# Eight unread products, one transfer for the first rows, and a new order in a four-stage transformer block

## The chip, the cores and the metric

The kernel runs on one core of a Trainium2 chip. Five engines work side by side, each through its own list of instructions in order: TensorE (PE, products and transposes into the eight PSUM banks), VectorE (DVE), ScalarE (ACT), GpSimd (POOL) and SyncE (SP, which issues most transfers). They wait for each other by semaphores only. The metric is the device time of one execution in microseconds (us).

## The reference

`x` is 2048 rows of 128 numbers. Four stages follow each other, each on the layer norm of what the one before left, and each adds its result to `x`:

```python
x = x + attn_a(layernorm(x), Wqkv, Wproj, bproj)   # linear attention, 16 heads of 8
x = x + ffn(layernorm(x), W_fc, W_proj)
x = x + attn_b(layernorm(x), Wq, Wk, Wv)           # one head, rotary, causal (one step ahead)
x = x + ffn(layernorm(x), W_fc, W_proj)
```

`attn_a` takes q and k through `elu + 1`, forms one 8 x 8 matrix per head from all keys and values, and divides by q times the sum of the keys. `ffn` is `square(relu(x Wfc)) Wproj` to 512 and back, followed by five steps of a spiking neuron, whose spikes are counted (five comparisons of y with fixed levels). `attn_b` is a softmax over keys up to one behind the query.

## The kernel before

The rows lie in sixteen tiles of 128. A group is four tiles; the MLP works in eleven jobs (0 to 4 in the first ffn, of 2, 2, 4, 4, 4 tiles; 5 to 10 in the second, of 4, 4, 4, 2, 1, 1 tiles). All stages run as one stream: the order of the steps on each engine stands in a table, `PLAN`, with one list per engine, and a program walks through each list and sets the waits. A step is a word such as `turn-0-2` (norm 0, group 2).

The steps that the text names, with the engine and the line of their work:

- `stats-n-g` (DVE L824, L828): the statistics of norm n, group g; `rstd` (POOL L597, L601) makes the scale from them. `rx-g` (DVE L392) scales the rows of a group.
- `turn-n-g` (PE): four transposes of a group into a bank, L1112 for norm 0 (groups 0 and 1 from the rows as they came, 2 and 3 from the scaled ones of `rx`), L1124 for the other norms. `xa` copies them out for norm 0; `hi`, `lo` and `full` (ACT L701, DVE L872, ACT L711) split them into a rounded part and a rest for the others. All turns of norms 1 to 3 and all `f2` use bank MB (bank_m).
- `kp-g`, `qp-g` (PE L1139): keys and queries of a group in bank S0, S1, P0, P1; the queries of a group go into the bank that its keys had, once `phik-g` has been made. `ek`, `rk`, `eq`, `rq` (ACT or DVE) are the two halves of `elu + 1`, `phik`, `phiq` (DVE L891) their sum. `acc-g` (PE L1201) sums keys times values in bank H0; `kx`, `kd`, `ks`, `kxt`, `diag`, `fold`, `ksb` turn the sums into one matrix. `eT` and `den` give the denominators of the first two jobs, `z`, `rec` and `qn` those of the later ones and the division; `qT`, `pr`, `x1` finish the stage.
- `f1-j-m`, `relu`, `sq`, `f2-j-t`, `y`, `spike-j-k`, `xf` (PE L1080 to L1082 and L1245, ACT L738, DVE L960, L971): job j of an MLP.
- `qkv-g-t`, `cos`, `sin`, `rot`, `tqk`, `qk_hi`, `qk_lo` (ql and kl, DVE L1006), then for each row tile i `s-i-c`, `score_copy`, `e`, `pt-i-jg`, `pt_copy`, `pv-i-jg`, `row_sum`, `o-i`: the second attention. The banks S0 and S1 are used in turn by `qkv` and `s`, P0 and P1 by `pt` and `tqk`.

A product of `f1`, `qkv` and `s` is three products of rounded 32-bit numbers (L1080, L1081, L1082); all others take plain 32-bit numbers, which the trace shows as two instructions each.

Before its list PE does nine products of ones, which nobody reads:

```python
pe.wait_ge(warm, 1)
for _ in range(WARM_UP):
    nc.tensor.matmul(H0[:], ones[:, 0:P], ones[:], start=True, stop=True)
pe.wait_ge(id_in, 16)
```

SP brings the first group of rows in two transfers of two tiles, with a semaphore each (`x_half`, `x_in[0]`); the first `stats` does two tiles behind the first and two behind the second.

## Time and profile before

| | us |
|---|---|
| median of three runs (lowest to highest) | 188.29 (188.0 to 189.47) |
| the profiled execution | 189.29 |
| its span, first to last instruction | 187.5 |
| PE busy in it | 174.0 |
| DVE, ACT, POOL busy | 154.3, 106.4, 57.2 |

All times of the trace count from the start of the span; 1.8 us of the profiled execution lie outside of it. A PE row's length is the time of one product through the array, and products overlap, so the distance from one start to the next tells what one costs in a stream. The granted clock (PEclk) is the share of 2.4 GHz that TensorE got.

### The profile page before, as it was taken

How to read it: one execution, taken by the hardware profiler on the slowest of the kernel's cores; microseconds unless marked ns; L12 is line 12 of the kernel's file. 1: busy time of each engine (PE TensorE's matmuls, PEld its weight loads, DVE VectorE, ACT ScalarE, POOL GpSimd, SP SyncE). 2: the span in 40 equal slices, each digit the busy share in tenths (PEclk: the TensorE clock that was granted, in tenths of full speed). 3: DMA queues.
4: the chain of work that ended last, by engine and by line, in shares of the span. 5: the costliest groups of instructions: out<-in, count | busy, mean ns of one | idle time of the engine just before them, and what ended most of it. 6: DMA issues, size and time to landing. Idle time of an engine off the chain costs nothing.

```text
span 187.5 us, 3880 instructions
## 1 busy us (share of the span) xinstructions
PE 174.0 (93%) x1239; PEld 154.8 (83%) x1239; DVE 154.3 (82%) x469; ACT 106.4 (57%) x256; POOL 57.2 (31%) x79
## 2 busy tenths in 40 slices
PE   7969986999999999899999999999999999999970
PEld 2669955898968869778889998999989999999960
DVE  1886789888899999998989579786868567989994
ACT  2584761669285795758874890643547172563450
POOL 3655365459356460143110723000000000701110
PEclk9978999999999999999999999999999999999998
DMA  5990000000000301200000000000000000001041
GB/s 173 309 276 13 5 2 0 0 3 2 0 0 6 112 0 46 70 2 0 4 2 0 0 3 0 0 3 2 0 3 0 0 0 5 0 2 59 9 130 29
DMA packets 9841, 5.96 MB, mean 32 GB/s; under 512 B 463, under 2 KB 9438, under 8 KB 9822
## 3 DMA queue, kind: packets, MB, share of 16 engines
q1 hardware_dynamic: 9534, 5.46, 10.0%
q10 hardware_dynamic: 288, 0.26, 0.5%
q8 instruction: 10, 0.16, 0.3%
q14 instruction: 9, 0.07, 0.1%
HBM read 4.66 MB, written 1.05 MB: 30 GB/s over the span
## 4 chain that ended last, share of the span: by engine, by line
PE 65%; DVE 17%; issue 9%; ACT 4%; POOL 3%; DMA 1%; DVEq 0%; ACTq 0%; POOLq 0%
PE bank_o L1318 13%; PE bank_m L1245 11%; PE bank_p L1306 7%; PE bank_s L1080 5%; PE bank_s L1082 5%; PE bank_s L1081 5%; DVE spiked L960 4%; PE bank_h L1080 3%; PE bank_h L1082 2%; PE bank_h L1081 2%; PE bank_m L1124 2%; PE bank_p L1139 2%; PE bank_h L1201 2%; POOL rstd L601 2%; DVE phi L1036 1%
## 5 line engine op out<-in xcount | busy, mean ns | idle before, releaser
L1318 PE MATMUL bank_o<-vone,pt 128*128 128x128 f32 x272 | 35.4, 275 | 0.0
L1318 PEld LDWEIGHTS bank_o<-vone,pt 128*128 128x128 f32 x272 | 33.6, 192 | 0.9 <-ACT pt L808 0.4
L1245 PE MATMUL bank_m<-wd,hid 128*128 128x128 f32 x256 | 32.0, 277 | 1.0 <-DVE hid L999 0.9
L1245 PEld LDWEIGHTS bank_m<-wd,hid 128*128 128x128 f32 x256 | 30.2, 192 | 2.2 <-ACT hid L751 1.1
L799 ACT ACTIVATE phi<-phi,negm 128x1024 f32<-128x1024 f32 (+9 forms) x23 | 21.4, 931 | 17.1 <-DVE negm L1039 17.0
L738 ACT ACTIVATE relu<-bank_h 128x512 f32<-128x512 f32 (+2 forms) x44 | 20.7, 483 | 16.3 <-PE bank_h L1082 13.5
L638 POOL TENSOR_TENSOR hid<-relu 128x512 f32<-128x512 f32 (+2 forms) x9 | 9.1, 1013 | 56.9 <-ACT relu L738 56.9
L960 DVE SCALAR_TENSOR_TENSOR spiked<-y,spiked 128x512 bf16<-128x512 f32 (+2 forms) x44 | 25.0, 567 | 0.7
L1032 DVE TENSOR_SCALAR_CACHE_REDUCE phi<-bank_s 128x512 f32<-128x512 f32 (+2 forms) x27 | 16.9, 641 | 6.4 <-PE bank_s L1082 6.2
L1306 PE MATMUL bank_p<-id_sb,phi 128*128 128x128 f32 x136 | 20.1, 274 | 0.2 <-ACT phi L799 0.2
L808 ACT COPY pt<-bank_p 128x512 f32<-128x512 f32 (+3 forms) x24 | 12.0, 514 | 11.3 <-PE bank_p L1306 11.0
L1306 PEld LDWEIGHTS bank_p<-id_sb,phi 128*128 128x128 f32 x136 | 15.9, 141 | 2.4 <-ACT phi L799 1.2
L1080 PE MATMUL bank_s<-kh,qh 128*128 128x512 f32 (+3 forms) x43 | 17.2, 400 | 0.7 <-ACT vone L788 0.3
L824 DVE BATCH_NORM_STATS2 stat<-xs 128x6 f32<-128x128 f32 x64 | 14.2, 279 | 4.0 <-DMA xs<-in_x 3.9
L597 POOL TENSOR_SCALAR veps<-mom 128x4 f32<-128x4 f32 (+2 forms) x19 | 5.6, 293 | 37.0 <-DVE mom L828 36.9
L1080 PE MATMUL bank_h<-xh,wh 128*128 128x512 f32 (+1 forms) x36 | 14.8, 412 | 1.0 <-DVE xl L872 0.9
L1081 PE MATMUL bank_s<-kl,qh 128*128 128x512 f32 (+3 forms) x43 | 15.0, 349 | 0.0
L1082 PE MATMUL bank_s<-kh,ql 128*128 128x512 f32 (+3 forms) x43 | 15.0, 349 | 0.0
L1015 DVE COPY pt<-bank_p 128x512 f32<-128x512 f32 (+2 forms) x16 | 9.9, 618 | 4.0 <-PE bank_p L1306 3.8
L1082 PE MATMUL bank_h<-xh,wl 128*128 128x512 f32 (+1 forms) x36 | 12.9, 357 | 0.0
L1081 PE MATMUL bank_h<-xl,wh 128*128 128x512 f32 (+1 forms) x36 | 12.8, 356 | 0.0
L601 POOL TENSOR_TENSOR rstd<-veps,mone 128x4 f32<-128x4 f32 (+2 forms) x11 | 10.5, 958 | 0.9
(157 smaller groups left out, 361.9 us busy)
## 6 DMA issues: line engine op xcount, KB each, us to landing
cos_sb<-in_cos SPq DMA_DIRECT2D x4, 256.0 KB, 4.1
sin_sb<-in_sin SPq DMA_DIRECT2D x4, 256.0 KB, 4.9
xs<-in_x SPq DMA_DIRECT2D x3, 256.0 KB, 5.1
out_x<-xs SPq DMA_DIRECT2D x3, 256.0 KB, 2.4
mask_sb<-in_mask SPq DMA_DIRECT2D x1, 320.0 KB, 5.8
xs<-in_x SPq DMA_DIRECT2D x2, 128.0 KB, 3.2
w_fc_sb<-in_w_fc SPq DMA_DIRECT2D x1, 256.0 KB, 5.4
wd<-in_w_down SPq DMA_DIRECT2D x1, 256.0 KB, 5.4
```

Source lines behind the costliest of these rows:

```text
L601: nc.gpsimd.tensor_tensor(rstd[:, n, ts], veps[:, n, ts], (mone if n % 2 else mhalf)[:, 0:nt], ALU.pow).then_inc(rstd_ready[n], 1)
L738: nc.scalar.activation(relu[:, m % 2, 0:width], (H0, H1)[m % 2][:, 0:width], ACT.Relu).then_inc(relu_ready, 1)
L799: nc.scalar.activation(s[:, a:b], s[:, a:b], ACT.Exp, bias=negm[:, i:i + 1], scale=1.0, accum_out=psums[:, i, p:p + 1]).then_inc(e_ready, 1)
L824: last = nc.vector.bn_stats(stat[:, n, t, :], xs[:, t, :])
L960: nc.vector.scalar_tensor_tensor(out=total, in0=y_j, scalar=LEVELS[k], in1=total, op0=ALU.is_gt, op1=ALU.add).then_inc(spiked_ready[j % 2], 1)
L1032: nc.vector.tensor_scalar(scores[i % 2][:, a:b], bank, SCALE, MASKED, ALU.mult, ALU.max, accum_out=cmax[:, i, c:c + 1]).then_inc(sc_ready, 1)
L1080: nc.tensor.matmul(dst, sh, mh, start=True, stop=False)
L1081: nc.tensor.matmul(dst, sh, ml, start=False, stop=False)
L1082: return nc.tensor.matmul(dst, sl, mh, start=False, stop=True)
L1245: last = nc.tensor.matmul(MB[:, C * t:C * t + C], hid[:, j % 2, m, P * t:P * t + P], wd[:, m, :], start=(m == 0), stop=(m == M - 1))
L1306: last = nc.tensor.transpose(bank[:, P * b:P * b + P], scores[i % 2][:, k0:k0 + P], id_sb[:])
L1318: last = nc.tensor.matmul(O[:, C * (i % TG):C * (i % TG) + C], pt[:, n % 3, P * b:P * b + P], v[:, k, :], start=(k == 0), stop=(k == i))
```

## The change

Three things. Eight steps `warm` come into PE's list, each the product of ones of the start, three behind `kp-0` and five behind `kp-1`, ahead of `turn-0-2`. The first four tiles of rows come in one transfer; `x_half` goes, and the first `stats` does its four tiles behind it. And all four lists of `PLAN` are written anew: on PE steps with rounded products stand more often next to each other, and some steps change engines (`xa-2` and `rk-3` from DVE to ACT, `eT` and `rq-1` from ACT to DVE, `qn-1` from POOL to DVE, some squares, copies of pt and y). ACT has 193 steps for 183, DVE 260 for 267, POOL 43 for 46. Nothing else of the computation changes.

```diff
 PLAN = {
     "pe": """
-turn-0-0 centre-0 turn-0-1 kp-0 kp-1 turn-0-2 qp-0 kp-2 turn-0-3 acc-0 qp-1 kp-3 qp-2 acc-1 eT acc-2 acc-3 qp-3 ksb
+turn-0-0 centre-0 turn-0-1 kp-0 warm-0 warm-1 warm-2 kp-1 warm-3 warm-4 warm-5 warm-6 warm-7 qp-0 turn-0-2 acc-0 kp-2
...
         def scale_rows(eng, g):
             eng.wait_ge(rstd_ready[0], g + 1)
-            if g == 0:
-                eng.wait_ge(x_half, 16)
             eng.wait_ge(x_in[g], 16)
...
         def copy_weights(eng, copy, k):
             eng.wait_ge(centred[0], 1)
+            if k:
+                eng.wait_ge(*done["wa", 0])
...
-            for dst, src, arrived in ((xs[:, 0:2, :], x_t[:, 0:2, :], x_half), (xs[:, 2:TG, :], x_t[:, 2:TG, :], x_in[0])):
-                sp.dma_start(dst, src).then_inc(arrived, 16)
-            for g in range(1, G):
+            for g in range(G):
                 sp.dma_start(xs[:, TG * g:TG * g + TG, :], x_t[:, TG * g:TG * g + TG, :]).then_inc(x_in[g], 16)
...
                     t0, nt = NORM_JOBS[n][g]
-                    if (n, g) == (0, 0):
-                        dve.wait_ge(x_half, 16)
-                    else:
-                        rows_ready(dve, n, g)
+                    rows_ready(dve, n, g)
                     for t in range(t0, t0 + nt):
-                        if (n, t) == (0, 2):
-                            rows_ready(dve, n, g)
                         last = nc.vector.bn_stats(stat[:, n, t, :], xs[:, t, :])
...
             for step in plan["pe"]:
-                if step[0] == "centre":
+                if step[0] == "warm":
+                    nc.tensor.matmul(H0[:], ones[:, 0:P], ones[:], start=True, stop=True)
+                elif step[0] == "centre":
...
                     if g < UNSCALED:
-                        if g == 0:
-                            pe.wait_ge(x_half, 16)
                         pe.wait_ge(x_in[g], 16)
```

PE in the opening, from the first transposition on, before (L1112 are the transposes of norm 0, L1098 centre, L1139 kp and qp, L1201 acc):

```order
L1112 MATMUL bank_m<-id_sb,xs 128x128 x4
L1098 MATMUL bank_o<-hid,centre 128x384
L1112 MATMUL bank_h<-id_sb,xs 128x128 x4
L1139 MATMUL bank_s<-wa,xa 128x128 x8
L1112 MATMUL bank_m<-id_sb,vone 128x128 x4
L1139 MATMUL bank_s<-wa,xa 128x128 x4
L1139 MATMUL bank_p<-wa,xa 128x128 x4
L1112 MATMUL bank_h<-id_sb,vone 128x128 x4
L1201 MATMUL bank_h<-vone,phi 128x129 x4
```

The same place of PE now (lines are a few lower, L1086 are the new products):

```order
L1107 MATMUL bank_m<-id_sb,xs 128x128 x4
L1095 MATMUL bank_o<-hid,centre 128x384
L1107 MATMUL bank_h<-id_sb,xs 128x128 x4
L1134 MATMUL bank_s<-wa,xa 128x128 x4
L1086 MATMUL bank_h<-ones 128x512 x3
L1134 MATMUL bank_s<-wa,xa 128x128 x4
L1086 MATMUL bank_h<-ones 128x512 x5
L1134 MATMUL bank_s<-wa,xa 128x128 x4
L1107 MATMUL bank_m<-id_sb,vone 128x128 x4
L1196 MATMUL bank_h<-vone,phi 128x129 x4
L1134 MATMUL bank_p<-wa,xa 128x128 x4
L1107 MATMUL bank_h<-id_sb,vone 128x128 x4
```

The two groups of keys are apart, qp-0 has moved ahead of the third transposition, and acc-0 ahead of kp-2 and the fourth.

DVE ahead of the first product of the MLP, before (xl is lo-1-0; den and rec ahead of it are rec-3, as rec-2 stands in the three rows above these):

```order
L835 TENSOR_TENSOR wl<-bank_h,wh 128x512
L835 TENSOR_TENSOR wl<-bank_m,wh 128x384
L933 TENSOR_TENSOR xs<-bank_p,xs 128x256
L913 TENSOR_REDUCE den<-ebuf 128x64
L922 TENSOR_SCALAR den<-den 128x64
L926 RECIPROCAL rec<-den 128x64
L872 TENSOR_TENSOR xl<-bank_m,xh 128x256
L454 TENSOR_TENSOR rbuf<-phi,rec 128x512
L933 TENSOR_TENSOR xs<-bank_s,xs 128x256
```

The same place of DVE now:

```order
L456 TENSOR_TENSOR rbuf<-phi,rec 128x256
L830 TENSOR_TENSOR wl<-bank_h,wh 128x512
L830 TENSOR_TENSOR wl<-bank_m,wh 128x384
L928 TENSOR_TENSOR xs<-bank_p,xs 128x256
L908 TENSOR_REDUCE den<-ebuf 128x64
L917 TENSOR_SCALAR den<-den 128x64
L921 RECIPROCAL rec<-den 128x64
L867 TENSOR_TENSOR xl<-bank_m,xh 128x256
L928 TENSOR_TENSOR xs<-bank_s,xs 128x256
L908 TENSOR_REDUCE den<-ebuf 128x64
L917 TENSOR_SCALAR den<-den 128x64
L921 RECIPROCAL rec<-den 128x64
```

The first three den and rec rows are rec-2 now, which has come down past w_lo-1, w_lo-2 and x1-0; rec-3 stands behind lo-1-0; qn-1 is new on DVE.

DVE in the second attention, now, around score_copy-9-2 (the row with the mask of 258 columns; the xl ahead of it is lo-3-1, the stat rows stats-3-1, the pt row pt_copy-8-2):

```order
L1027 TENSOR_SCALAR phi,cmax<-bank_s 128x512
L1045 RECIPROCAL rsum<-psums 128x1
L1010 COPY pt<-bank_p 128x128
L867 TENSOR_TENSOR xl<-bank_m,xh 128x512
L819 BN_STATS stat<-xs 128x6 x4
L823 BN_AGGR mom<-stat 128x2 x4
L1031 ISA phi,cmax<-bank_s,mask_sb 128x258
L1031 ISA cmax 128x1
L1034 TENSOR_REDUCE negm<-cmax 128x1
```

The same place before:

```order
L1036 ISA phi,cmax<-bank_s,mask_sb 128x258
L1036 ISA cmax 128x1
L1039 TENSOR_REDUCE negm<-cmax 128x1
L824 BN_STATS stat<-xs 128x6 x4
L828 BN_AGGR mom<-stat 128x2 x4
L1015 COPY pt<-bank_p 128x128
L872 TENSOR_TENSOR xl<-bank_m,xh 128x512
L1015 COPY pt<-bank_p 128x512
L504 TENSOR_TENSOR rsin<-qk,sin_sb 128x1024
```

The statistics, the copy and lo-3-1 have moved from behind score_copy-9-2 to ahead of it.

## Rows read from the trace of the kernel before

**Rows 1.** The page's part 1, busy us, share of the span and instructions.
```profile
PE 174.0 (93%) x1239; PEld 154.8 (83%) x1239; DVE 154.3 (82%) x469; ACT 106.4 (57%) x256; POOL 57.2 (31%) x79
```

**Rows 2.** Waits of PE, whole span: waited for, us in total, times, longest.
```profile
PE bank_m L1112 <- DVE vone L392: 1.8, 1, 1.8
```

**Rows 3.** Table by 10 us: busy PE, PEld, DVE, ACT, POOL, granted clock.
```profile
70.00:80.00 10.00, 9.26 (x73) 8.33 (x74) 9.80 (x29) 6.14 (x17) 0.90 (x1) 1.00 0.18 54
...
140.00:150.00 10.00, 10.00 (x77) 9.44 (x76) 7.20 (x26) 4.45 (x9) 0.00 (x0) 1.00 0.01 2
```

**Rows 4.** The same table by microsecond, around the fall of the clock.
```profile
12.00:13.00 1.00, 1.00 (x8) 1.00 (x7) 1.00 (x3) 0.43 (x2) 0.00 (x0) 0.52 1.16 321
...
16.00:17.00 1.00, 1.00 (x12) 1.00 (x11) 0.94 (x2) 0.50 (x2) 0.00 (x0) 1.00 0.00 0
```

**Rows 5.** Chain of waits in the first 36 us: start, length, what.
```profile
11.57 1.63 PE bank_s L1139 x8
...
14.90 0.77 PE bank_h L1112 x4
...
16.56 0.89 PE bank_s L1139 x8
...
20.13 0.44 PE bank_o L1148 x4
```

**Rows 6.** Timeline of the opening, in brackets the idle time before and its releaser.
```profile
1.30 4.02 PE L1087 MATMUL bank_h<-ones 128*128 128x512 bf16 x9 [1.30 <-POOL ones L583]
...
3.35 0.48 DVE L824 BATCH_NORM_STATS2 stat<-xs 128x6 f32<-128x128 f32 x2 [2.46 <-DMA xs<-in_x]
...
5.09 0.49 DVE L824 BATCH_NORM_STATS2 stat<-xs 128x6 f32<-128x128 f32 x2 [1.26 <-DMA xs<-in_x]
...
7.03 2.02 PE L1139 MATMUL bank_s<-wa,xa 128*128 128x128 f32 x16
...
9.21 1.16 ACT L485 ACTIVATE ebuf<-bank_s,rstd 128x128 f32<-128x128 f32 x4
...
10.88 0.66 PE L1112 MATMUL bank_m<-id_sb,vone 128*128 128x128 f32 x4 [1.83 <-DVE vone L392]
```

**Rows 7.** Timeline, DVE's copy of the sums.
```profile
22.93 0.28 DVE L847 COPY kx<-bank_h 128x128 f32<-128x128 f32 x1
```

**Rows 8.** DMA issues of the page: count, KB each, median us to landing.
```profile
xs<-in_x SPq DMA_DIRECT2D x3, 256.0 KB, 5.1
```

**Rows 9.** Timeline of DVE and PE ahead of the MLP's first product.
```profile
28.63 0.41 DVE L933 TENSOR_TENSOR xs<-bank_p,xs 128x256 f32<-128x256 f32 x1
...
29.67 1.31 DVE L922 TENSOR_SCALAR den<-den 128x64 f32<-128x64 f32 x1
...
31.48 0.36 DVE L872 TENSOR_TENSOR xl<-bank_m,xh 128x256 fp32r<-128x256 f32 x1
...
31.99 0.36 PE L1080 MATMUL bank_h<-xh,wh 128*128 128x256 f32 x1 [0.88 <-DVE xl L872]
```

**Rows 10.** Timeline of PE at job 3, and DVE's kl of the third group.
```profile
56.64 0.41 PE L1080 MATMUL bank_s<-wh,xh 128*128 128x384 f32 x1 [0.45 <-ACT vone L788]
...
57.88 3.81 PE L1245 MATMUL bank_m<-wd,hid 128*128 128x128 f32 x32
...
95.30 0.69 DVE L1006 TENSOR_TENSOR kl<-bank_p,kh 128x512 fp32r<-128x512 f32 x1
```

**Rows 11.** Timeline of PE where transposes are followed by rounded products.
```profile
160.68 0.38 PE L1124 MATMUL bank_m<-id_sb,xs 128*128 128x128 f32 x2
160.82 0.48 PE L1080 MATMUL bank_s<-kh,qh 128*128 128x512 f32 x1
161.13 0.40 PE L1081 MATMUL bank_s<-kl,qh 128*128 128x512 f32 x1
161.36 0.39 PE L1082 MATMUL bank_s<-kh,ql 128*128 128x512 f32 x1
```

**Rows 12.** Timeline of DVE in the tail: the last update.
```profile
185.23 0.29 DVE L971 SCALAR_TENSOR_TENSOR xs<-spiked,xs 128x128 f32<-128x128 bf16 x1
```

More of the change, by code:

```diff
@@ L161 @@
-phiq-1 phiq-2 kd kx ks kxt rec-0 diag rec-1 phiq-3 rec-2 w_lo-1 w_lo-2 x1-0 rec-3 lo-1-0 qn-3 x1-1 sq-0-0 qT-2
-stats-1-0 lo-1-1 sq-0-3 x1-2 rec-4 sq-1-0 stats-1-1 x1-3 lo-1-2 stats-1-2 spike-0-0 sq-1-3 spike-0-1 spike-0-2 sq-2-0
-stats-1-3 spike-0-3 x1-4 y-1 spike-0-4 spike-1-0 spike-1-1 spike-1-2 spike-1-3 spike-1-4 xf-0 xf-1 sq-3-0 y-2
-stats-2-0 spike-2-0 lo-2-0 spike-2-1 stats-1-4 spike-2-2 lo-1-4 spike-2-3 spike-2-4 sin-0 cos-0 xf-2 rot-0-1 rot-0-0
-stats-2-1 lo-2-1 spike-3-0 spike-3-1 qk_lo-0-0 spike-3-2 qk_lo-0-1 spike-3-3 score_copy-0-0 cos-1 score_copy-1-0 sin-1
@@ L171 @@
-score_copy-9-2 stats-3-1 pt_copy-8-2 lo-3-1 pt_copy-9-0 sin-3 cos-3 rot-3-0 pt_copy-9-1 row_sum-8 o-8 score_copy-10-0
-score_copy-10-1 qk_lo-3-0 score_copy-10-2 qk_lo-3-1 row_sum-9 o-9 score_copy-11-0 score_copy-11-1 pt_copy-10-1
-score_copy-11-2 score_copy-11-3 row_sum-10 pt_copy-11-0 o-10 score_copy-12-0 score_copy-12-1 row_sum-11 sq-6-1
-pt_copy-11-1 score_copy-12-2 score_copy-12-3 sq-6-0 o-11 y-5 score_copy-13-0 score_copy-13-1 score_copy-13-2
-pt_copy-12-0 lo-3-2 score_copy-13-3 row_sum-12 pt_copy-12-2 sq-6-2 spike-5-0 stats-3-2 pt_copy-13-1 o-12
```

104 lines of the change are left out of this document (58 added, 46 removed).

## The prediction

> **What bounds the kernel now.** I read the page first: TensorE (PE) is busy for 174.0 of 187.5 us [rows 1]. Then the list of PE's waits and the table by stretch, to learn where the other 13 us lie. PE's waits are few and early: 1.8 us before the third transposition of the first norm [rows 2] and 0.9 us before the first product of the MLP [rows 9] are the longest behind the start and ahead of the tail. From 96 us on the list of PE's waits is empty until 177, and a stretch in there is busy 10.00 of 10 us [rows 3]. So the first half sets how late the dense half starts, and the dense half can only lose.
>
> The table by microsecond shows a second loss that no wait list has: the granted clock is 0.52 on the mean of the microsecond from 12 us, and 1.00 again in that from 16 [rows 4]. What PE did before it fell: it stood idle for 1.83 us up to 10.88, in wait for rx-2 [rows 6]. The chain of waits prices the low level (1.2 GHz against 2.4): eight products cost 1.63 us there and 0.89 after it, four transposes 0.77 against 0.44 [rows 5]. Two groups of eight (qp-0, kp-2) and one of transposes ran low: 2 x (1.63 - 0.89) + (0.77 - 0.44) = 1.8 us, all on the chain.
>
> **The eight products of ones.** They fill the idle 1.8 us: three behind kp-0, five behind kp-1. The nine at the start took 4.02 us, 0.43 each [rows 6]; products at the high level take about half of what they take at the low (0.89 to 1.63), so eight cost about 1.75 us high and 3.4 low. They read nothing that is late and nobody reads them, so they cost nothing while the step behind them waits anyway. It does: qp-0 needs the bank that phik-0 frees.
>
> I pass through the opening, with durations of [rows 5, 6]: eight products 0.89, four transposes 0.44, a full-width DVE pass 0.65, an ACT step of four pieces 1.16. PE: kp-0 from 7.03 to 7.9, ones to 8.55, kp-1 to 9.45, ones to 10.55. ACT ends ek-0 and rk-0 at 10.4 (in the other sequence, same sum) [rows 6]. DVE: phik-0 to 11.05, rx-2 11.7, rx-0 12.3, rx-3, rx-1, phik-1 14.6. PE: qp-0 11.1 to 12.0, turn-0-2 12.45, acc-0 13.35, kp-2 14.25, turn-0-3 14.7, qp-1 15.6, acc-1 16.5, kp-3 17.4, eT 17.85, qp-2 18.75, acc-2 19.65. acc-3 waits for phik-3, which is late on DVE behind rq-1 (ACT does xa-3 before eq-1): 19.85, so acc-3 ends at 20.75 and kx starts at 21.0. Before: 22.93 [rows 7]. So 1.9 us are gained, though turn-0-2 itself comes at 12.0 instead of 10.88, since phik-0 now stands ahead of rx-2 on DVE.
>
> **First rows in one transfer.** The halves let DVE do two of four bn_stats at 3.35 us; the other two start at 5.09, when the second half is there [rows 6]. With one transfer all four wait: 0.48 us of DVE work moves behind the landing. The landing is bounded by 3.3 (the first half) and 5.09 (the second); I take 5.0, since the same bytes stand ahead of it on the queue. PE does not see it, its warm-up lasts to about 5.2. The 0.48 us on the statistics are hidden in the pass above, because phik-0 (10.4) stands ahead of rx-2 on DVE, and the rstd that rx-2 waits for is late by less. If phik-0 were earlier they would show: 0.5 us at most. The page lists the three transfers of 256 KB of x at a median of 5.1 us to landing [rows 8], so a whole one need not come sooner. The Trainium skill, DMA: Bandwidth & Descriptors, section Anatomy of one DMA, gives each transfer a fixed cost of about 2 us, mostly the receipt, which favours one transfer; by it alone the rows would be there near 4 us (an estimate), and the sum would stay, as PE is still in its warm-up. No row here shows an end so early: the second half, issued half a microsecond behind the first, came 1.7 us behind it.
>
> **From kx to the first product of the MLP.** Before, x1-0 ran at 28.63 and then rec-3 stood on DVE ahead of lo-1-0: its steps hold DVE from there to 31.48, one of them for 1.31 us, and only then does lo-1-0 run, which the first product waits for so that it starts at 31.99 [rows 9]. Now rec-2 stands there, with its weighed queries ready. By hand: rec-1 24.6, qn-1 on DVE 25.0, w_lo 26.2. ACT: eq-3 to 23.1, the weight copies to 25.4, ksb 25.65, qT-0, fold 26.3; pr-0, x1-0 27.2; rec-2 1.45 us to 28.65, lo-1-0 29.05, first product 29.4 with the hops between engines. That is 2.6 us ahead of before, 0.7 more than at kx. A loss stands beside it: ksum's copy now waits behind the weight copies on ACT, so z-2 starts at 25.7 on POOL, and x1-2 gains only 0.9 us. PE has other work there.
>
> **The middle, to s-7-0.** The last wait of the chain before the dense half is kl of the third group, done at 96.0, then s-7-0 [rows 10]. DVE is the full engine there, busy 9.80 of 10 us in one stretch of it [rows 3]. Up to there its order holds 0.5 us more work than before, at their widths (rq-1, eT, qn-1, qn-4, y-0, sq-2-1 and qT-4 in; xa-2, rk-3, qT-2, four squares and a copy of pt out). The same pass, step by step, gives f2-3 at 54.9 against 57.88; some of it is the 0.45 us that PE waited at 56.64 for the first copy of qkv [rows 10], which stood behind hi-1-4 on ACT and now stands ahead of it. Then kl at 92.6: a gain of 3.4. A pass without any queueing is too kind over 60 us, so I carry 2.6, no more: this term is 0, bounds -0.8 (the pass) and +2.1 (DVE's load eats all but 0.5 of the gain).
>
> **Equal kinds together.** Switches from plain 32-bit products to the rounded ones go from 53 to 31 on PE. It is tempting to price one at 0.08 us, since the first rounded product after transposes reads 0.48 us and the next 0.40. The starts say otherwise: from the two transposes at 160.68 over L1080 to L1081 at 161.13 are 0.45 us, which is 2 x 0.11 (a quarter of 0.44 each) + 0.23 (L1081 to L1082), with nothing left over [rows 11]. I take 0 for the 22 switches; the other end is 22 x 0.08 = 1.8.
>
> **The dense half.** All work before s-7-0 is the same but for the ones, so PE has as much left as before. New waits: qkv-3-1 needs the bank that score_copy-9-2 frees, and lo-3-1 with stats-3-1 (0.65 + 1.25) now stand ahead of it on DVE: PE has 1.6 us of work to cover 2.0, so 0.45. tqk-3 needs two banks whose copies stand behind sin-3, cos-3 and rot-3-0 on DVE: 0.4. The later rows come out without a wait. Spikes of jobs 5 and 6 and y-6 moved ahead of score_copy-15-0, 4.1 us of DVE work. Term: +0.85, bounds 0 and +4.1.
>
> **The tail.** o-15 follows the last product of row 15 in both, and the end is the chain to xf-10 at 185.23 [rows 12]. DVE has three spikes fewer behind o-15, y-9 goes to ACT ahead of relu-10-2. 0, within 0.3.
>
> **Sum.** -2.6 + 0 + 0.85 = -1.75: the profiled execution's 189.29 (span 187.5) becomes 187.5. It lies 1.0 above the median of the timed runs (188.29; 188.0 to 189.47). Part of this may be the fall of the clock itself, which need not come in every run, and then less is there to gain. I carry half the 1.0: **187.0**, 0.7% below the median.
>
> **Rivals.** (a) The ones buy nothing. The Trainium skill, TensorE: Matmul & The Clock Gate, section HAM oscillation, blames falls of the clock on idle gaps longer than the one seen here. As a mechanism here: the fall comes from the cold start and not from the 1.8 us gap, or timed runs do not have it. Then 1.8 of the 2.6 goes: 189.29 - 0.8 + 0.85 = 189.3 by the profiled execution, 188.5 by the median. For it: runs differ by 1.5 us. Against: the fall stands right behind the gap [rows 4]. (b) The middle keeps its whole pass and no wait is new: 187.0 - 0.8 - 0.85 = 185.3. For it: the passes; against: DVE full to 96. (c) Slower: the spikes ahead of the score copies hold up PE in rows 9 to 15. Price 4.1 in place of 0.85: 190.3. It decides once PE's waits behind s-7-0 pass 4.0. For it: no wait was there before, so each is new; against: DVE idles 28% of a stretch there [rows 3].
>
> **How the numbers follow.** A measurement tells about 1% (1.9 us) from no change. Forecast 0.46 (186.0 to 188.0), (a) 0.20, (b) 0.18, (c) 0.16. Faster by over 1% (below 186.4): (b) and over a third of the forecast, 0.36. Slower (above 190.2): most of (c), 0.13. Else 0.51. The range 185.2 to 189.6 leaves out the far parts of (b) and (c).
>
> **What would show it.** Clock 1.00 from 10 to 16 us; kx near 21.0; first product of the MLP near 29.4; s-7-0 near 93.4; after it waits of PE near 0.9 us at qkv-3-1 and tqk-3. Wrong if the clock still falls, if s-7-0 stays at 96, or if PE waits over 2 us behind it.

## The result: 1.3% slower, and the profile after

The changed kernel takes 190.74 us in the median of 9 executions (189.57 to 191.34); the kernel before took 188.03 beside it (187.25 to 190.39, 9). The ratio is 1.013, with a 95% interval of 1.0096 to 1.0165: slower by some 1.0 to 1.7%. The prediction said 187.0 and at most 189.6, so both the sign and the range were wrong. The profiled execution takes 190.56, with a span of 188.7. Medians in this document are over all executions, and the ratios leave out three that ran in a second, slower state (two of pool_bias, one of the kernel before in the batch of open_old).

The page of the changed kernel, busy time by engine and the transfer of the rows, against [rows 1, 8]:

```profile
PE 175.1 (93%) x1247; PEld 154.3 (82%) x1247; DVE 152.0 (81%) x465; ACT 110.5 (59%) x265; POOL 51.9 (27%) x76
...
xs<-in_x SPq DMA_DIRECT2D x4, 256.0 KB, 4.7
```

PE is busy 1.1 us longer although the low clock is gone; the eight products of ones are in it. DVE and POOL do less than before and ACT 4.1 us more, at 59% of the span, so over the whole span no engine has become too full.

PE's waits in the changed kernel (us in total, times, longest), against [rows 2]:

```profile
PE bank_p L1209 <- ACT vnext L422: 1.1, 1, 1.1
PE bank_h L1075 <- DVE xl L867: 1.1, 2, 0.8
PE bank_s L1075 <- ACT vone L788: 1.0, 3, 0.4
PE bank_m L1240 <- DVE hid L994: 0.9, 1, 0.9
PE bank_m L1164 <- DVE xl L867: 0.6, 1, 0.6
```

The 1.8 us ahead of the third transposition are gone. In their place stand shorter waits. The longest ends at 26.87, ahead of pr-0, and took 0.5 before; the others listed end from 29.96 on.

The table by stretch of the changed kernel, with the columns of [rows 3, 4]:

```profile
12.00:13.00 1.00, 1.00 (x12) 1.00 (x11) 1.00 (x3) 0.51 (x3) 0.00 (x0) 1.00 1.15 290
...
140.00:150.00 10.00, 10.00 (x69) 8.95 (x68) 6.58 (x25) 3.43 (x7) 1.26 (x2) 1.00 0.00 0
```

The clock is 1.00 where it read 0.52 [rows 4], and in the dense half PE is as full as before [rows 3].

The timeline of the changed kernel's opening, up to the first product of the MLP, against [rows 6, 7, 9]:

```profile
4.21 0.87 DVE L819 BATCH_NORM_STATS2 stat<-xs 128x6 f32<-128x128 f32 x4 [3.33 <-DMA xs<-in_x]
...
7.05 1.13 PE L1134 MATMUL bank_s<-wa,xa 128*128 128x128 f32 x8
...
8.01 0.81 PE L1086 MATMUL bank_h<-ones 128*128 128x512 bf16 x3
...
9.55 1.24 PE L1086 MATMUL bank_h<-ones 128*128 128x512 bf16 x5
...
12.30 0.60 PE L1107 MATMUL bank_m<-id_sb,vone 128*128 128x128 f32 x4
...
21.29 0.29 DVE L842 COPY kx<-bank_h 128x128 f32<-128x128 f32 x1 [0.65 <-PE bank_h L1196]
...
29.96 0.36 PE L1075 MATMUL bank_h<-xh,wh 128*128 128x256 f32 x1 [0.78 <-DVE xl L867]
```

The kx copy comes at 21.29 (forecast 21.0, before 22.93) and the first MLP product at 29.96 (forecast 29.4, before 31.99). So far the forecast holds. The same view further on, against [rows 10, 12]:

```profile
57.28 0.91 PE L1240 MATMUL bank_m<-wd,hid 128*128 128x128 f32 x6
...
95.77 0.51 PE L1075 MATMUL bank_s<-kh,qh 128*128 128x512 f32 x1
...
183.29 1.13 PE L1240 MATMUL bank_m<-wd,hid 128*128 128x128 f32 x8 [0.89 <-DVE hid L994]
...
186.43 0.29 DVE L966 SCALAR_TENSOR_TENSOR xs<-spiked,xs 128x128 f32<-128x128 bf16 x1
```

f2-3-0 comes at 57.28 (57.88 before), s-7-0 at 95.77 (96.04 before), the last f2 group at 183.29 (182.09 before), the last update 1.20 later than before. A gain of 2.03 at the first product is 0.6 at f2-3, 0.3 at s-7-0, and a loss of 1.2 at the end.

### The profile page after: what moved, and what is told of

Read it like the earlier page. It is cut to its first block, busy times and chain, and to the rows that moved or that the text cites. A ratio compares the mean times of both kernels' runs of the same rounds, so it can differ in the third digit from the quotient of the medians.

```text
span 188.7 us, 3899 instructions
## 1 busy us (share of the span) xinstructions
PE 175.1 (93%) x1247; PEld 154.3 (82%) x1247; DVE 152.0 (81%) x465; ACT 110.5 (59%) x265; POOL 51.9 (27%) x76
## 4 chain that ended last, share of the span: by engine, by line
PE 61%; ACT 4%; issue 2%; DVE 2%; POOL 1%; ACTq 0%; POOLq 0%
PE bank_o L1313 16%; PE bank_m L1240 12%; PE bank_p L1301 8%; PE bank_s L1075 6%; PE bank_s L1077 5%; PE bank_s L1076 5%; PE bank_h L1077 2%; PE bank_h L1076 2%; PE bank_h L1075 2%; PE bank_m L1119 2%; PE bank_p L1276 2%; ACT relu L738 1%; PE bank_h L1221 1%; ACT vone L788 1%; POOL rstd L601 1%
## 5 line engine op out<-in xcount | busy, mean ns | idle before, releaser
L1313 PE MATMUL bank_o<-vone,pt 128*128 128x128 f32 x272 | 34.8, 275 | 0.0
L1313 PEld LDWEIGHTS bank_o<-vone,pt 128*128 128x128 f32 x272 | 32.6, 192 | 0.3
L808 ACT COPY pt<-bank_p 128x512 f32<-128x512 f32 (+3 forms) x27 | 13.7, 524 | 15.2 <-PE bank_p L1301 9.7
L638 POOL TENSOR_TENSOR hid<-relu 128x512 f32<-128x512 f32 (+2 forms) x8 | 6.5, 811 | 31.6 <-ACT relu L738 31.6
L1075 PE MATMUL bank_h<-xh,wh 128*128 128x512 f32 (+1 forms) x36 | 14.0, 388 | 1.1 <-DVE xl L867 1.1
L751 ACT ACTIVATE hid<-relu 128x512 f32<-128x512 f32 (+2 forms) x24 | 12.3, 524 | 0.6
L763 ACT ACTIVATE y<-bank_m,rstd 128x128 f32<-128x128 f32 x19 | 5.6, 371 | 10.9 <-PE bank_m L1240 10.8
```

The lines of the kernel that those rows point to most:

```text
L808: nc.scalar.copy(pt[:, n % 3, 0:P * nb], (P0, P1)[n % 2][:, 0:P * nb]).then_inc(*one(done["pt_copy", i, jg]))
L1075: nc.tensor.matmul(dst, sh, mh, start=True, stop=False)
L1313: last = nc.tensor.matmul(O[:, C * (i % TG):C * (i % TG) + C], pt[:, n % 3, P * b:P * b + P], v[:, k, :], start=(k == 0), stop=(k == i))
```

## The experiments

The kernels differ in PE's order, so a milestone can flatter: a step may have been moved from ahead of it to behind it. I therefore compare at four points up to which PE has issued the same set of steps in every order (the ones aside): kp-0, the first key product; f2-3-0; s-7-0; and f2-10-0, the last group of down products. The table is worked out from the starts of these steps in each profiled execution, in us. The start of kp-0 itself lies between 6.50 and 7.99, ahead of every step that was moved, so the other columns count from it.

```
                 kp-0  kp-0 to f2-3-0  kp-0 to s-7-0  s-7-0 to f2-10-0
before           7.03      50.85           89.01          86.05
control          6.64      49.29           87.49          86.05
ones_old         7.99      49.31           87.48          86.01
one_transfer     7.26      49.15           87.32          86.00
ones_single      7.67      49.32           87.86          86.00
after            7.05      50.23           88.72          87.52
no_ones          6.65      51.87           90.36          87.58
open_new         6.92      51.00           89.83          86.03
dense_old        7.68      50.26           88.75          86.95
dense_new        6.85      51.21           89.76          87.61
open_old         6.68      52.42           90.90          87.51
pool_bias        7.12      50.95           89.44          87.62
pe_apart         6.95      50.26           88.75          89.19
rx_first         7.23      50.24           88.93          87.60
scores_apart     6.50      49.95           88.43          87.72
both             7.58      52.60           91.08          89.24
bias_late        6.97      51.29           89.84          86.04
f111_back        7.34      51.50           89.98          87.57
```

One execution stands behind each row. Rows with the same orders and no fall of the clock in the opening lie up to 0.5 us apart at s-7-0 (87.32 to 87.86 in the orders of before, 88.43 to 88.75 in the changed ones), and less in the dense half (86.00 to 86.05 in the seven rows with the whole of the old orders there). The clock fell to its lower level in six of these executions ahead of the tail: before, dense_new, no_ones and open_old between 11 and 16 us, open_old again at 32, scores_apart at 28 and both at 30.

### The kernel before once more (control)

No edit: it tells how far two executions of one kernel lie apart.

> The kernel before, unchanged, timed against itself, so that its own executions are seen with span and granted clock. The profiled execution of before lost 1.8 us in the opening while the granted clock was 0.52, and its mean clock was 0.987. If that is how this kernel usually runs (opening theory), most executions show a mean clock of about 0.987 and a median near 188 us. If the fall was a matter of the one profiled execution (clock theory), most show 0.993 or more, the profile taken now has 1.00 at 12 to 13 us, and the opening of the changed kernel never had 1.8 us to win back: the median is 188.0 and the quickest near 187.3.

Measured: 188.45 (187.36 to 189.47, 12), ratio 0.9995 [0.9968, 1.0022]. Its profiled execution took 187.36, 1.93 less than the one that the prediction was made from, and the table by microsecond says why (columns as in [rows 4]):

```profile
12.00:13.00 1.00, 1.00 (x11) 1.00 (x11) 1.00 (x3) 1.00 (x5) 0.13 (x1) 1.00 1.16 333
```

The same kernel, and no fall of the clock, though PE waited here too. (Of the 1.93, 0.39 lie ahead of kp-0 and 1.52 between kp-0 and s-7-0.) Its timeline:

```profile
10.15 0.66 PE L1112 MATMUL bank_m<-id_sb,vone 128*128 128x128 f32 x4 [1.49 <-DVE vone L392]
...
20.75 0.28 DVE L847 COPY kx<-bank_h 128x128 f32<-128x128 f32 x1
...
29.80 0.68 DVE L454 TENSOR_TENSOR rbuf<-phi,rec 128x512 f32<-128x512 f32 x1
...
30.03 0.36 PE L1080 MATMUL bank_h<-xh,wh 128*128 128x256 f32 x1 [0.86 <-DVE xl L872]
```

kx at 20.75 and the first MLP product at 30.03, with the old code: the changed kernel's 21.29 and 29.96 are no gain on this execution. Over 86 executions of the kernel before, 39 show a mean clock of 0.988 or less, at a median of 189.38 us, and 47 show 0.991 or more, at 188.17. If this mean tells of the fall, it costs some 1.2 us, in under half of the executions. The mean is a rough sign: the profiled execution of dense_new has the fall and a mean of 0.990, that of bias_late has none and 0.991, as its last three microseconds are at the lower level.

### Half of the orders at a time (open_new, dense_old, dense_new, open_old)

Each joins the two kernels' lists at a point that both reach with the same work: at the end of the opening (den-1 on PE) or at s-7-0. The three with the name of a part have that part changed or undone.

open_new, the changed kernel with the orders of before behind the opening:

```diff
-kvm den-1 centre-1 centre-2 qT-0 fold pr-0 qT-1 turn-1-0 pr-1 f1-0-0 f1-0-1 qT-2
+kvm den-1 fold centre-1 centre-2 qT-0 pr-0 qT-1 turn-1-0 qT-2 pr-1 f1-0-0 f1-0-1
...
```

> The opening of the changed kernel (its ones, the single first transfer, and its orders up to the end of norm 0's reciprocals), with the orders of before for all that follows. If the opening's gain is real and only what follows gave it away (theory of the dense half and theory of the middle alike), about 2 us less than before: 186.0 to 186.5. If the orders of the middle make no difference because a wait there takes what the opening gave (theory of the absorbed gain), 187.5 to 188. If the clock does not fall in the usual execution of before (clock theory), 188.0 to 188.5, for the 8 products then buy nothing.

dense_old, the changed kernel with the orders of before from s-7-0 on:

```diff
-f1-5-3 s-7-0 s-7-1 pt-6-0 pt-6-1 s-7-2 s-8-0 pv-6-0 pv-6-1
+f1-5-3 s-7-0 pt-6-0 pt-6-1 s-7-1 s-7-2 pv-6-0 pv-6-1 s-8-0
...
```

> The changed kernel up to row 7 of the scores, and from there the orders of before. Theory of the dense half (the waits of TensorE after 96 us, 1.9 us in the changed kernel's trace against 0.5 in that of before, are the loss): 1.4 us less than the changed kernel, 189.2 to 189.4, and no wait over 0.1 us between 100 and 175 us. Theory of the middle (what the opening gave is lost between 30 and 95 us, and the dense half follows whatever comes): within 0.4 us of the changed kernel, 190.4 to 190.8.

dense_new, the kernel before with the changed orders from s-7-0 on:

```diff
-pv-5-1 s-7-0 pt-6-0 pt-6-1 s-7-1 s-7-2 pv-6-0 pv-6-1 s-8-0
+pv-5-1 s-7-0 s-7-1 pt-6-0 pt-6-1 s-7-2 s-8-0 pv-6-0 pv-6-1
...
```

> The kernel before up to row 7 of the scores, and from there the orders of the changed kernel. Theory of the dense half: 1.4 us more than before, 189.3 to 189.6, with waits of TensorE of 0.25 us or more near 102 and 120 us. Theory of the middle: within 0.4 us of before, 187.8 to 188.4.

open_old, the kernel before with the changed orders behind the opening:

```diff
-kvm den-1 fold centre-1 centre-2 qT-0 pr-0 qT-1 turn-1-0 qT-2 pr-1
+kvm den-1 centre-1 centre-2 qT-0 fold pr-0 qT-1 turn-1-0 pr-1
...
```

> The changed kernel with the opening of before (no ones, first rows in two transfers, the orders of before up to the fold). With the new opening and the orders of before behind it the time was 190.59, 2.2 us over before, so an opening that costs (theory of the late opening: the third rows are scaled 1.3 to 1.7 us later on VectorE and the third transposition starts at 12.2 to 12.9 us against 10.2 in an execution of before at full clock) gives 1 to 1.5 us less than the changed kernel: 189.2 to 189.8. Theory of the opening as forecast (it wins, and what follows loses): more than the changed kernel, 191.5 or over.

Measured: open_new 190.59, ratio 1.0119 [1.0087, 1.015]; dense_old 190.19, 1.0085 [1.0055, 1.0116]; dense_new 189.81, 1.0068 [1.0042, 1.0094]; open_old 192.52, 1.0191 [1.0148, 1.0234].

The dense half is separable. In the table's last column the old orders take 86.0, the new ones 87.5 to 87.6, whatever ran before them; dense_new's median pays 1.45 against its neighbour's 188.36. Only dense_old shows 0.9 more than 86.0, and most of it is a wait at s-9-1 that neither kernel has, so it comes from the join:

```profile
108.00 0.50 PE L1074 MATMUL bank_s<-kh,qh 128*128 128x512 f32 x1 [0.64 <-ACT vone L787]
```

The opening and the middle do not separate. New opening with old middle (open_new) is worse than either kernel up to s-7-0 (89.83, with no fall of the clock). Old opening with new middle (open_old) is slower still (90.90), but its clock fell twice, so how much of that is the order isn't shown. A likely reason, not shown, is that each opening hands over its queries and weights in the order that its own middle takes them.

### The ones and the transfer by themselves (ones_old, one_transfer, no_ones, ones_single)

ones_old, the kernel before with the eight products; no_ones is the reverse edit on the changed kernel:

```diff
-turn-0-1 kp-0 kp-1 turn-0-2 qp-0 kp-2
+turn-0-1 kp-0 warm-0 warm-1 warm-2 kp-1 warm-3 warm-4 warm-5 warm-6 warm-7 turn-0-2 qp-0 kp-2
```

> The kernel before with nothing but the 8 products of ones ahead of its third transposition. Clock theory: no execution has the mean clock of 0.984 to 0.987 that 9 of 29 executions of before showed, the third transposition starts between 10.2 and 11.2 us as before, the slowest executions (189 us and over) go, and the median is 0.2 to 0.5 us under that of before, some 188.0. If the ones themselves hold up TensorE's queue, the transposition starts later than VectorE's scaled rows, and the median is 0.3 to 1.7 us over before.

> The changed kernel without its 8 products of ones. Their 2.0 us of TensorE's queue end at 10.8 us, and the product behind them waits for VectorE until 11.3 us anyway, so they hide: the same time within 0.3 us where the clock holds, and an opening with granted clock 0.5 for 2 to 3 us (mean clock 0.984 to 0.987) and 1 to 2 us more where it falls. If the ones delay what follows, 0.5 us or more less than the changed kernel at full clock.

one_transfer, the kernel before with its first rows in one transfer (and the waits that go with it, as in the change):

```diff
-            for dst, src, arrived in ((xs[:, 0:2, :], x_t[:, 0:2, :], x_half), (xs[:, 2:TG, :], x_t[:, 2:TG, :], x_in[0])):
-                sp.dma_start(dst, src).then_inc(arrived, 16)
-            for g in range(1, G):
+            for g in range(G):
...
```

> The kernel before with its first rows in one transfer of 256 KB in place of two of 128 KB, and the copy of the value weights waiting for the first copy; the orders are those of before. In the traces the first statistics start at 3.36 with two transfers and at 4.04 to 4.21 with one, and their reciprocal roots at 5.29 against 5.4 to 5.6: 0.1 to 0.4 us more than before if the rows are on the path that opens the kernel (188.5 to 188.8), within 0.1 us if they are not.

ones_single, both edits together, all orders as before:

> The kernel before with the two parts of the change that its orders have nothing to do with: the 8 products of ones at the same place and the first rows in one transfer. Apart, each was within 0.2% of before; the ones took away the executions at a mean clock of 0.984 to 0.988 (20 of 52 of before, none of 12 with the ones) and the transfer cost nothing. If both hold: no execution over 189.2, median 187.9 to 188.4, 0.1 to 0.4 us under before, at the edge of what can be told. If one arrival of rows for two delays the start: 188.5 to 188.9.

Measured: ones_old 188.59 (188.1 to 189.15, 12), ratio 0.9988 [0.9957, 1.0019], each of its executions at a mean clock of 0.992 or more. one_transfer 188.27, 0.9984 [0.9954, 1.0014]. no_ones 191.83 (191.47 to 191.9, 6), 1.0153 [1.0111, 1.0195], each at 0.988 or 0.989. Its table and timeline:

```profile
12.00:13.00 1.00, 1.00 (x6) 1.00 (x6) 1.00 (x3) 0.06 (x1) 0.00 (x0) 0.50 1.18 307
```

```profile
10.94 1.63 PE L1133 MATMUL bank_s<-wa,xa 128*128 128x128 f32 x8 [2.27 <-DVE phi L885]
```

Without the ones PE idles for 2.27 us, the clock falls to the lower level, and a group of eight takes 1.63 us, as in [rows 5]. In the table no_ones is 1.64 behind the changed kernel at f2-3-0 and at s-7-0: this is what the ones buy there. By the medians, which come from two batches, it is 1.1, by the ratios 0.4. In ones_old they cost nothing against control (49.31 for 49.29). The transfer is worth nothing that can be told from noise.

ones_single took 188.32 (187.74 to 188.73, 12) beside 188.78 for the kernel before, ratio 0.9975 [0.9952, 0.9998]: the change's two cheap parts without its orders are the only version whose interval stays below 1, and only just. Its expectation counted on the ones to take away the low mean clocks, and five of its twelve executions show 0.988. These took 188.29 to 188.53, while executions of the kernel before at 0.988 took 189.17 or more; whether and where the clock fell in the five isn't known, as the profiled execution is not among them (0.993).

### The opening's order on DVE and PE (rx_first)

The changed kernel, with the scaled rows of the third transposition ahead of phik-0 again:

```diff
-wa-1 phik-0 rx-2 rx-0
+rx-2 wa-1 phik-0 xa-2 rx-0
...
-warm-7 qp-0 turn-0-2 acc-0
+warm-7 turn-0-2 qp-0 acc-0
```

(The first pair is DVE's, the second PE's; xa-2 leaves ACT's list for DVE's.)

> The changed kernel with the third rows scaled ahead of the first feature map on VectorE, transposed ahead of the first query product on TensorE and copied on VectorE, as in before; the ones stay. The third transposition should start at 10.3 to 11.0 instead of 12.30. Theory of the late transposition (it is what the opening's chain waits for): norm 0's sums end 0.5 to 1.5 us earlier (21.3 now), and the time is 0.5 to 1.3 us less than the changed kernel, 189.4 to 190.2. Theory that TensorE is the opening's bound from 12 us on and only the order within it changes: within 0.3 us.

Measured: 190.92, ratio 1.0132 [1.0094, 1.017], and in the table the changed kernel to within 0.01 at f2-3-0. turn-0-2 comes at 10.82 in place of 12.30, and nothing behind it comes earlier: from 12 us on PE has hardly a gap in the opening (busy 1.00 in the microseconds shown above), so the likely reading is that only the sum of its work counts there, not which of two steps is first.

### The middle: POOL's order (pool_bias, bias_late)

The timeline of the changed kernel between 24 and 41 us:

```profile
24.14 0.63 POOL L456 TENSOR_TENSOR rbuf<-phi,rec 128x256 f32<-128x256 f32 x1 [13.03 <-DVE phi L886]
24.72 1.54 POOL L616 TENSOR_TENSOR xs<-xs,bias 128x512 f32<-128x512 f32 x1
26.40 3.72 POOL L446 TENSOR_TENSOR ebuf<-phi,ksum 128x512 f32<-128x512 f32 x3
...
30.07 1.09 POOL L456 TENSOR_TENSOR rbuf<-phi,rec 128x512 f32<-128x512 f32 x1
...
31.21 0.66 PE L1164 MATMUL bank_o<-id_sb,rbuf 128*128 128x128 f32 x4 [0.31 <-POOL rbuf L456]
...
31.98 2.98 POOL L616 TENSOR_TENSOR xs<-xs,bias 128x512 f32<-128x512 f32 x2
...
32.34 1.48 DVE L456 TENSOR_TENSOR rbuf<-phi,rec 128x512 f32<-128x512 f32 x1
33.74 0.41 DVE L867 TENSOR_TENSOR xl<-bank_m,xh 128x256 fp32r<-128x256 f32 x1
...
34.29 0.63 PE L1164 MATMUL bank_m<-id_sb,rbuf 128*128 128x128 f32 x4 [0.59 <-DVE xl L867]
...
39.08 0.59 ACT L701 CAST xh<-bank_m 128x512 fp32r<-128x512 f32 x1 [2.37 <-PE bank_m L1119]
...
40.53 0.47 PE L1075 MATMUL bank_h<-xh,wh 128*128 128x512 f32 x1 [0.34 <-DVE xl L867]
```

POOL stands idle for 13.03 us, since qn-0 is ahead of everything in its queue and waits until DVE has made the last phiq (the releaser in the row at 24.14; the first reciprocal was there before); then the additions of the bias and the z steps come all at once. PE waits at qT-2, qT-3 and f1-2-0. One reason for qT-3's wait is in the DVE row at 32.34: a weighing that takes 0.68 us in control takes 1.48 beside POOL's bias additions of 31.98 to 34.96, and lo-1-1 and qT-3 come behind it.

pool_bias, the changed kernel with the three additions ahead of qn-0, in the idle time:

```diff
-qn-0 bias-0 z-2 z-3 z-4 qn-2 sq-0-1 bias-1 bias-2
+bias-0 bias-1 bias-2 qn-0 z-2 z-3 z-4 qn-2 sq-0-1
```

> The changed kernel with one move on GpSimd's queue: the additions of the bias to rows 0 to 11 stand ahead of the first division of queries, as in before. In the changed kernel's trace GpSimd stood 13.0 us idle behind that division, made the additions between 24.7 and 35 us, beside VectorE, and TensorE waited 0.52 us for the query transposition at 31.21 and 0.77 us for the one at 34.29. Theory of the blocked queue (this is what the new order loses between the first MLP product and the first down product, where it takes 5.73 us against 4.01): 0.7 to 1.2 us less than the changed kernel, 189.6 to 190.0, and the stretch 4.6 to 5.0 us. Theory that the loss there is TensorE's own order (the query transpositions moved behind that of the norm, one bank): within 0.3 us of the changed kernel, 190.4 to 190.9.

Measured: 191.56, ratio 1.0133 [1.0084, 1.0182]; 0.7 behind the changed kernel at f2-3-0. The weighing is short again and qT-3's wait falls to under 0.1 us:

```profile
33.45 0.66 DVE L456 TENSOR_TENSOR rbuf<-phi,rec 128x512 f32<-128x512 f32 x1
```

But the additions now stand beside DVE's scaling of the first rows. That line's four passes (shortest, median, longest ns), in the changed kernel and then in pool_bias, with the first addition and a later pass of DVE beside the other two:

```profile
L392 DVE TENSOR_TENSOR vone<-xs,rstd x4: 682/684/685, 11.1 to 12.9; 128x512 f32<-128x512 f32 x4
```

```profile
L392 DVE TENSOR_TENSOR vone<-xs,rstd x4: 684/684/1764, 11.2 to 13.0; 128x512 f32<-128x512 f32 x4
```

```profile
12.60 1.60 POOL L616 TENSOR_TENSOR xs<-xs,bias 128x512 f32<-128x512 f32 x1 [1.47 <-DVE vone L392]
...
16.95 1.75 DVE L886 SCALAR_TENSOR_TENSOR phi<-hid 128x512 f32<-128x512 f32 x1
```

One pass of the line takes 1764 ns in place of 684, and a sum of elu's halves (L886) 1.75 us in place of 0.68: each starts while an addition of POOL runs and ends some 0.5 us behind its end. The expectation of bias_late below speaks of 0.9 us for each pass, which is the mean of one long and three short ones. The Trainium skill, SBUF — State Buffer, section SBUF: two separate sides, says that GpSimd and VectorE share a pair of ports as an exclusive lock, which a VectorE operation with two inputs in SBUF needs against a GpSimd operation that reads SBUF, and that the later of the two waits for the whole of the other. By that rule an addition must hold any such pass that starts while it runs, wherever it stands, and the trace agrees, at both places: 0.68 became 1.48, and 0.684 became 1.764. At the first MLP product pool_bias is 1.04 behind the changed kernel, counted from kp-0, and 0.72 at f2-3-0: the early place costs 1.0 in the opening and saves 0.3 behind it, so the late additions are some 0.3 of the 0.94 that the changed kernel loses against control up to f2-3-0.

bias_late, the reverse on the kernel before:

```diff
-bias-0 bias-1 bias-2 z-2 qn-0 z-3 qn-1 qn-2 z-4
+z-2 qn-0 bias-0 z-3 qn-1 qn-2 z-4 bias-1 bias-2
```

> The kernel before with the additions of the bias moved on GpSimd's queue as the change has them: behind the first division of queries. In the changed kernel the early place cost 1.0 us at 11 to 23 us (VectorE's additions beside it took 0.9 us each in place of 0.6) and the late place 0.8 us at 31 to 36 us. Theory that GpSimd and VectorE slow each other wherever both work: the opening of before at full clock gets 0.3 to 1.0 us shorter up to norm 0's sums and the stretch from the first MLP product to the first down product 0.5 to 1.0 us longer, together within 0.5 us of before (188.2 to 188.9). If only the late place costs, 0.5 to 1.0 us more than before.

Measured: 190.13 (189.07 to 191.45, 12), ratio 1.0056 [1.0022, 1.0089]. Counted from turn-0-2, 0.4 us are gained against control up to acc-3, and more than that is lost by qT-1 and f2-0-0; s-7-0 comes 1.5 later. (Counted from kp-0 it is 2.35, but 0.8 of that is the wait ahead of turn-0-2 below, behind rows that landed late in this execution.) So the late place is worth less than the early one in the orders of before. It has the longest wait ahead of turn-0-2 of all, and yet its clock stays up:

```profile
11.30 0.66 PE L1112 MATMUL bank_m<-id_sb,vone 128*128 128x128 f32 x4 [2.33 <-DVE vone L392]
```

```profile
12.00:13.00 1.00, 1.00 (x9) 1.00 (x10) 1.00 (x2) 0.31 (x2) 0.14 (x1) 1.00 1.17 334
```

### Single steps of PE put back (f111_back, pe_apart, both, scores_apart)

f111_back, the changed kernel with f1-1-1 where it stood before:

```diff
-pr-2 qT-3 f1-1-0 f1-1-1 f2-0-0 f2-0-1 pr-3 turn-1-2 f1-1-2
+pr-2 qT-3 f1-1-0 f2-0-0 f2-0-1 pr-3 turn-1-2 f1-1-1 f1-1-2
```

> The changed kernel with one MLP product step of the second job (0.35 us) back behind the transposition of the third job's rows, where before has it. In the changed kernel 1.4 us of TensorE's work stand between that transposition and the product that needs its split rows, in before 1.93 us, and the round trip through ScalarE and VectorE takes 1.95 us in both; TensorE waits 0.57 us. Theory of lost cover: the wait there falls to 0.2 to 0.25 us, the first down product starts 0.35 us earlier with at most 0.2 us more wait, and from 42 us on TensorE is 0.15 to 0.4 us earlier (against the first key product). Theory that VectorE or ScalarE is out of time: nothing is gained by 42 us.

Measured: 191.69, ratio 1.0157 [1.0114, 1.0201], 1.27 behind the changed kernel at f2-3-0. The timeline:

```profile
39.72 0.39 ACT L738 ACTIVATE relu<-bank_h 128x256 f32<-128x256 f32 x1 [3.61 <-PE bank_h L1077]
40.62 0.58 ACT L701 CAST xh<-bank_m 128x512 fp32r<-128x512 f32 x1
...
42.06 0.47 PE L1075 MATMUL bank_h<-xh,wh 128*128 128x512 f32 x1 [1.23 <-DVE xl L867]
```

ACT's queue still has the relu of f1-1-1 early. It stands for 3.61 us on it, and the cast behind it, which f1-2-0 needs, comes at 40.62 in place of 39.08. Here a step put back on one engine only blocked another engine's queue.

Three of the changed kernel's waits in the dense half, in its timeline (weight loads are listed where PE's own wait shows on them), the last with the DVE rows ahead of it:

```profile
102.01 0.19 PEld L1075 LDWEIGHTS bank_s<-kh,qh 128*128 128x128 f32 x1 [0.35 <-DVE phi L1027]
...
119.85 0.86 PEld L1276 LDWEIGHTS bank_p<-id_sb,rot 128*128 128x128 f32 x8 [0.25 <-issue]
...
137.15 0.35 DVE L1054 SCALAR_TENSOR_TENSOR osb<-vnext,phi,bank_o 128x128 f32<-128x128 f32 x1 [1.14 <-PE bank_o L1313]
137.53 0.35 DVE L1060 SCALAR_TENSOR_TENSOR xs<-osb,rsum,xs 128x128 f32<-128x128 f32 x1
...
137.94 0.42 PEld L1119 LDWEIGHTS bank_m<-id_sb,xs 128*128 128x128 f32 x4 [0.19 <-DVE xs L1060]
```

s-8-2 at 102.01 waits for a score copy, tqk-3 at 119.85 for its banks, and turn-3-2 at 137.94 for row 11's result, while DVE itself was idle for 1.14 us for that row's product. At turn-3-2 DVE is not late for being full: PE asks sooner after it has given DVE the input. At tqk-3 it may be: DVE has no gap from 114.26 to that wait.

pe_apart, the changed kernel with other PE work between the five such pairs; both has the edit of pool_bias too:

```diff
-s-7-2 s-8-0 pv-6-0 pv-6-1 pt-7-0
+s-7-2 pv-6-0 pv-6-1 s-8-0 pt-7-0
...
-pt-12-1 turn-3-2 pt-12-2 pv-12-0
+pt-12-1 pt-12-2 pv-12-0 turn-3-2
...
-turn-3-3 pv-14-0
+pv-14-0 turn-3-3
...
-turn-3-4 pv-15-0
+pv-15-0 turn-3-4
...
-f1-9-2 f1-9-3 turn-3-5
+f1-9-2 turn-3-5 f1-9-3
```

> The changed kernel with five moves on TensorE alone, each putting work of another kind back between steps that wait for one another: the first score chunk of row 8 behind the value products of row 6, the transpositions of norm 3 behind one value product in rows 12, 14 and 15, the last one ahead of the last product of its predecessor. Theory of the lost cover (equal kinds together leave VectorE no time to read a bank or to add a row before TensorE comes for it): the waits of 0.30 us at row 8, 0.17, 0.17 and 0.12 us at the transpositions and 0.3 of 0.74 us at the last MLP job go, and it is 0.7 to 1.1 us less than the changed kernel, 189.6 to 190.0. Theory of the full engine (VectorE has no slack in the dense half, and a wait removed comes back at the next step): within 0.3 us of the changed kernel.

> The two edits together, on GpSimd's queue and on TensorE's. If each removes waits of its own on the path, their gains add: 1.4 to 2.2 us less than the changed kernel, 188.5 to 189.3, about the time of before. If one wait hides the other: no better than the better one alone, 189.6 to 190.0.

Measured: pe_apart 192.16, ratio 1.0176 [1.0137, 1.0215]; both 193.5, 1.0269 [1.0228, 1.0311], so the two edits don't mend each other. In pe_apart the dense half takes 89.19, 1.67 more than in the changed kernel: the waits moved and grew, as here, where pt-12-2 now comes too early for its copied input:

```profile
138.24 0.63 PE L1301 MATMUL bank_p<-id_sb,phi 128*128 128x128 f32 x4 [0.33 <-ACT pt L808]
```

scores_apart, the changed kernel with the two score products of row 13 ahead of turn-3-2 again:

```diff
-pv-11-2 pt-12-0 pt-12-1 turn-3-2
+pv-11-2 s-13-0 pt-12-0 s-13-1 pt-12-1 turn-3-2
...
-pt-12-3 s-13-0 s-13-1 f1-7-0
+pt-12-3 f1-7-0
```

> The changed kernel with two score chunks of row 13 back where before has them: one behind the last value product of row 11, one behind the first transposition of row 12, 1.4 us of products ahead of norm 3's transposition. In the changed kernel VectorE stood idle for 1.14 us until that value product was done, added the row at 137.15 to 137.88, and TensorE waited 0.17 us for it. Theory of lost cover: that wait and the 0.09 us at the fourth chunk of row 12 change by no more than 0.05 us elsewhere, the row arrives before it is wanted, and TensorE reaches the first MLP product of that job 0.1 to 0.25 us earlier (against the first key product) than in the changed kernel; the time is too close to tell, 190.4 to 190.8. Theory that VectorE is out of time: the wait stays, or comes back at the next transpositions in full.

Measured: 191.35 (189.82 to 191.62, 4), ratio 1.0117 [1.0066, 1.0168]; the dense half takes 87.72, 0.2 more than in the changed kernel. The timeline:

```profile
138.39 0.60 PE L1119 MATMUL bank_m<-id_sb,xs 128*128 128x128 f32 x4
...
140.50 0.19 PEld L1075 LDWEIGHTS bank_h<-xh,wh 128*128 128x128 f32 x1 [0.31 <-issue]
```

turn-3-2 has no wait any more, and f1-7-0, two microseconds on, has one instead.

This profiled execution shows one thing more. Its order up to there is the changed kernel's, with the eight products, and its clock fell all the same, behind shorter waits than those ahead of the falls in the opening:

```profile
28.00:29.00 1.00, 0.97 (x6) 0.68 (x4) 0.93 (x4) 0.37 (x1) 1.00 (x2) 0.58 0.00 0
```

```profile
26.33 0.68 PE L1209 MATMUL bank_p<-fold,vnext 128*128 128x128 f32 x4 [1.12 <-ACT vnext L422]
```

It is the quickest of its four executions (189.82), and reaches f2-3-0 at 49.95 where the changed kernel takes 50.23. So the fall cost nothing that shows here, and a low mean clock need not go with a long time: the changed kernel's quickest (189.57) is its only one under 0.99.

## Why the prediction was wrong, and where it was right

Three steps failed: the 1.8 us of the fall, taken from one execution as a loss of the kernel, and two terms that were too small, the middle at 0 and the dense half at +0.85.

**"The eight products of ones": the mechanism was right, the base was not.** In the profiled execution the clock stays at 1.00 and the ones are free. What the fall had cost was over-sized: control, the same kernel without it, is 1.52 quicker up to s-7-0, and 0.34 of that lie ahead of turn-0-2, where the second half of the rows had landed later (statistics at 5.09, in control at 4.31). So the clock's part is 1.2 for the 1.8 of the sum. And this loss was one execution's. The sum took all of it and carried "half the 1.0" at its end as a correction, without lowering the term. Over 86 executions it is 1.2 us in 39 of them, so some 0.5 on the mean, and on the median of all (188.70 against 188.17); the nine beside the changed kernel, at 188.03, hardly have it. The "timed runs do not have it" of rival (a) was the better reading, though its sum by the median, 188.29 - 0.8 + 0.85, is 188.3 and not 188.5, and it too is below the time measured.

**"From kx to the first product of the MLP": the milestone flattered.** 2.03 of the 2.6 came, but qT-2, 0.44 us of PE work, had been moved from ahead of that product to behind it, and nearly all the rest is the clock and the late rows again: control reaches its product at 30.03. At equal points the changed opening is even with control (turn-1-0 at 21.27 behind kp-0 in the one, 21.24 in the other). rec-2 in the place of rec-3 bought nothing.

**"The middle, to s-7-0": this term was 0 and is +1.2** (88.72 against 87.49 behind kp-0), inside its bounds of -0.8 and +2.1. The hand pass took every DVE duration as in the trace of before; it missed that POOL's late additions stretch one weighing from 0.68 to 1.48 us, and that POOL idles for 13.03 us behind qn-0. "PE has other work there" was said of the late z steps; PE waited at qT-2, qT-3 and f1-2-0. The late additions are some 0.3 of the loss, by pool_bias; how the rest divides isn't shown. One of the prediction's own signs of being wrong came with it: s-7-0 stands at 95.77, near the 96 of before.

**"The dense half" was +0.85 and is +1.47** (87.52 against 86.05). The two waits named are there and shorter than forecast: 0.15 at qkv-3-1 for 0.45, 0.26 at tqk-3 for 0.4. The rest comes from "The later rows come out without a wait", which failed: s-8-2, pv-8-0, s-11-3, s-12-3, three turns and f1-10-0 wait 0.1 to 0.3 us more each; with the two they come to 1.8, and 0.4 of waits that before had at f2-9-0 and turn-3-5 are gone. Rival (c)'s mechanism, spikes holding up the score copies, does not show: no step of row 15 waits over 0.1 us, and DVE was idle just ahead of the row that turn-3-2 waits for. (c) had the right sign with a wrong cause.

**"Equal kinds together" at 0 and "The tail" at 0 held.** Far fewer switches saved nothing that shows: the dense half got longer. From f2-10-0 to the end of the span it takes 5.41 us in both kernels. The single transfer landed ahead of the 5.0 taken, with statistics at 4.21, and that changes nothing. The estimate near 4 that the prediction set beside the 5.0 was nearer.

**The sum.** By the measured terms it is -1.52 + 1.23 + 1.47 = +1.18, so 189.29 becomes 190.5; the profiled execution took 190.56. All terms come from the same few executions, so that they add up proves nothing more. Against an execution without the fall, the opening is worth 0 and the change costs 2.7, as the two medians do (190.74 - 188.03).

**What stays open.** That executions of the kernel before with a low mean clock had their fall in the opening is argued: of its own two profiled executions one had it there, and scores_apart and both show that the clock can fall later, with the ones in place. Which moved steps cause the 1.47 of the dense half isn't settled: both mends in it moved the waits and did not remove them. What the rest of the middle's 1.23 comes from isn't either. Undoing one engine's new order alone, against the other engines' new ones, wasn't tried.
